# Scan towers: order of the preparation pieces, later products around two steps, 8 of 32 products on GpSimd

### What is the reference?

```python
def _ssm_dir(u, z, cw, cb, xw, dw, db, Al, Dv):
    uc = silu(causal_conv(u, cw, cb))
    dbl = einsum('bld,ed->ble', uc, xw)
    dtr, Bm, Cm = dbl[..., :R], dbl[..., R:R + N], dbl[..., R + N:]
    dt = softplus(einsum('blr,dr->bld', dtr, dw) + db)
    y = selective_scan(uc, dt, -exp(Al), Bm, Cm, Dv)   # h = exp(dt*A)*h + dt*u*B;  y = sum_n h_n*C_n + u*D
    return y * silu(z)

res = hid + res
u, z = split(rms(res, nw) @ ipw)
out = (_ssm_dir(u, z, forward) + reverse(_ssm_dir(reverse(u), reverse(z), backward))) @ opw
```

### Which lines change?

Three tables and two orders change. PLAN lets the convolutions (now cf and cb in turn) alternate with u, then z, in slots 4 to 15, where they stood in slots 8, 10 and 12 to 15; z2 moves from slot 11 to slot 14. POOLED has 8 steps instead of 6. Where step 19 or 27 is concerned, VectorE does the next scan ahead of the product: the order becomes scan 18, scan 19, product 18, scan 20, product 19, and scan 27, scan 28, product 27, product 28. TensorE does all pieces of a slot before it sums the last step's G, instead of the first piece only.

```diff
 PLAN = {
-    0: ["square", "scale"], 1: ["meansq", "kf0"], 2: ["o0", "xn"], 3: ["o1", "A"],
-    4: ["u0", "kf1"], 5: ["u1", "kf2"], 6: ["u2", "kb0"], 7: ["z0", "kb1"], 8: ["cf0", "kb2"], 9: ["z1"], 10: ["cf1"],
-    11: ["z2"], 12: ["cf2"], 13: ["cb0"], 14: ["cb1"], 15: ["cb2"], 17: ["silu"], 19: ["kD"],
+    0: ["square", "scale"], 1: ["meansq", "kf0"], 2: ["o0", "xn", "kb0"], 3: ["o1", "A"],
+    4: ["u0", "kf1"], 5: ["cf0", "kb1"], 6: ["u1", "kf2"], 7: ["cb0", "kb2"], 8: ["u2"], 9: ["cf1"], 10: ["z0"],
+    11: ["cb1"], 12: ["z1"], 13: ["cf2"], 14: ["z2"], 15: ["cb2"], 17: ["silu"], 19: ["kD"],
     20: ["xf"], 21: ["xb"], 22: ["df0", "df1"], 23: ["df2", "db0"], 24: ["db1", "db2"], 25: ["plus"],
     28: ["qf"], 29: ["qb"], 31: ["A>"],
 }
+POOLED = (6, 10, 14, 17, 20, 23, 26, 30)
 SPARES = (19, 27)
-POOLED = (6, 11, 16, 20, 23, 26)
+DUE = {n: [] for n in range(STEPS)}
+for _n in range(STEPS):
+    if _n not in POOLED:
+        DUE[_n + 1 if _n in SPARES or _n + 1 in SPARES else _n].append(_n)
...
@@ ScalarE, make_E
                 elif n == SPARES[0]:
+                    act.wait_ge(s["z_done"], 3 * b + 6)
                     act.wait_ge(s["conv_done"], 6 * b + 12)
@@ VectorE, step
                     dve.tensor_tensor_scan(out, h, w, 0.0, ALU.mult, ALU.add).then_inc(s["H_done"], 1)
-                    return
-                dve.tensor_tensor_scan(h, h, w, 0.0, ALU.mult, ALU.add).then_inc(s["H_done"], 1)
+                else:
+                    dve.tensor_tensor_scan(h, h, w, 0.0, ALU.mult, ALU.add).then_inc(s["H_done"], 1)
+                for k in DUE[n]:
+                    weigh(it, k)
+                if n == 0 and not first_window(it):
+                    gate(it - 1, blk + NB - 1)
+
+            def weigh(it, n):
...
@@ TensorE, window
                     here = [at for at in pieces(n, it, lay, blk) if mine(at[0])]
-                    for at in here[:1]:
+                    for at in here:
                         piece(*at)
                     if n > 0:
                         sum_up(it, lay, blk, n - 1)
...
-                    for at in here[1:]:
-                        piece(*at)
```

More of the change, by code:

```diff
@@ L250 @@
           if name in OUTS or name == "meansq" or name[0] in "uzcxd" and name != "xn"]
+CONVS = [name for name in PAIRED if name[0] == "c"]
 def towers(nc, B, p, depth):
@@ L608, in piece @@
                     c = int(name[2])
-                    act.wait_ge(s["conv_full"], 6 * b + 3 * d + c + 1)
+                    act.wait_ge(s["conv_full"], 6 * b + CONVS.index(name) + 1)
                     if c == 0:
@@ L676, in step @@
                     dve.tensor_tensor_scan(out, h, w, 0.0, ALU.mult, ALU.add).then_inc(s["H_done"], 1)
-                    return
-                dve.tensor_tensor_scan(h, h, w, 0.0, ALU.mult, ALU.add).then_inc(s["H_done"], 1)
+                else:
[5 more added lines that the diff above has]
+            def weigh(it, n):
+                g, q = STEPS * it + n, n // GROUP
                 wait(dve, s["sum_done"], g - RING + 1)
@@ L686, in step @@
                                   ALU.mult).then_inc(s["G_done"], 1)
-                if n == 0 and not first_window(it):
-                    gate(it - 1, blk + NB - 1)
             def gate(b, blk):
@@ L777, in piece @@
                     pe.wait_ge(s["u_done"], 3 * b + c + 1)
-                    pe.wait_ge(s["conv_diag"], lay * 6 + 3 * d + c + 1)
-                    to = claim_pair(name, blk, "conv_done", 6 * b + 3 * d + c + 1)
+                    pe.wait_ge(s["conv_diag"], lay * 6 + CONVS.index(name) + 1)
+                    to = claim_pair(name, blk, "conv_done", 6 * b + CONVS.index(name) + 1)
                     for j in range(4):
```

### What did one profiled run look like?

How to read it: one execution, slowest core, us unless ns; L and a number is a source line. 1 busy time by engine, 2 the same in 40 slices (tenths; PEclk the granted TensorE clock), 3 DMA queues, 4 the chain that set the end, 5 groups by cost and what they waited for, 6 DMA issues and landing times. The chain is left out here.

```text
span 20956.5 us, 187869 instructions
## 1 busy us (share of the span) xinstructions
PE 17636.4 (84%) x54582; PEld 9829.1 (47%) x54582; DVE 18375.8 (88%) x12567; ACT 12636.3 (60%) x25309; POOL 17153.9 (82%) x9478
## 2 busy tenths in 40 slices
PE   5567888888888888888888888888888888888879
PEld 2244444444444444444444444444444444444446
DVE  6847999999999999999999999999999999999942
ACT  4525666666666666666666666666666666666621
POOL 5727888888888888888888888888888888888820
PEclk6669999999999999999999999999999999999989
DMA  1103343333333333333333344443333334334310
GB/s 46 36 22 87 103 101 101 102 102 100 102 102 100 102 103 100 103 102 100 102 102 101 101 102 101 101 102 101 101 102 102 101 102 102 101 101 103 100 41 4
DMA packets 950634, 1930.77 MB, mean 92 GB/s; under 512 B 119772, under 2 KB 136296, under 8 KB 949064
## 3 DMA queue, kind: packets, MB, share of 16 engines
q1 hardware_dynamic: 949608, 1918.75, 35.4%
HBM read 1902.09 MB, written 16.22 MB: 92 GB/s over the span
## 5 line engine op out<-in xcount | busy, mean ns | idle before, releaser
L455 POOL TENSOR_TENSOR tw_W<-tw_dtu,tw_Bs 128x864 f32<-128x864 f32 x6144 | 12273.3, 2018 | 960.3 <-DVE tw_E L678 738.4
L741 PE MATMUL tw_y<-tw_G,ident 128*128 128x512 f32 (+1 forms) x24576 | 10260.7, 545 | 1974.2 <-DVE tw_G L683 1258.0
L557 ACT ACTIVATE tw_E<-tw_dt,tw_A 128x288 f32<-128x288 f32 x17280 | 7744.0, 492 | 3306.0 <-DVE tw_G L683 3260.1
L678 DVE TENSOR_TENSOR_SCAN tw_E<-tw_E,tw_W 128x864 f32<-128x864 f32 x4608 | 9002.5, 1954 | 668.8 <-ACT tw_E L557 602.0
L741 PEld LDWEIGHTS tw_y<-tw_G,ident 128*128 128x128 f32 x24576 | 4476.9, 192 | 6872.2 <-issue 3498.7
L683 DVE TENSOR_TENSOR tw_G<-tw_E,tw_Cs 128x864 f32<-128x864 f32 x4608 | 4875.4, 1058 | 594.0 <-DVE tw_E L678 31.3
L464 POOL TENSOR_TENSOR tw_G<-tw_G,tw_Cs 128x864 f32<-128x864 f32 x1152 | 2318.4, 2013 | 993.5 <-DVE tw_G L676 985.8
L782 PE MATMUL tw_pairs<-tw_upad,tw_diag 128*128 128x288 f32 x9216 | 2469.9, 410 | 1.4 <-ACT tw_ucz L614 1.4
L676 DVE TENSOR_TENSOR_SCAN tw_G<-tw_E,tw_W 128x864 f32<-128x864 f32 x1152 | 2244.2, 1948 | 9.4 <-ACT tw_E L557 8.3
L782 PEld LDWEIGHTS tw_pairs<-tw_upad,tw_diag 128*128 128x128 f32 x9216 | 1746.6, 190 | 642.7 <-issue 5.5
L614 ACT ACTIVATE tw_ucz<-tw_pairs,tw_vecs 128x288 f32<-128x288 f32 x1152 | 576.3, 500 | 1881.1 <-PE tw_pairs L782 1881.1
(11 more groups left out here) (235 smaller groups left out, 11869.7 us busy)
## 6 DMA issues: line engine op xcount, KB each, us to landing
tw_Bs<-tw_kept SPq DMA_DIRECT2D x3072, 288.0 KB, 4.5
tw_Cs<-tw_kept SPq DMA_DIRECT2D x3072, 288.0 KB, 3.7
fm_Bs<-fm_kept SPq DMA_DIRECT2D x64, 288.0 KB, 4.5
fm_Cs<-fm_kept SPq DMA_DIRECT2D x64, 288.0 KB, 3.7
tw_w_in<-in_t_w_in SPq DMA_DIRECT2D x24, 576.0 KB, 4.8
tw_kept<-tw_dbc SPq DMA_DIRECT2D x384, 36.0 KB, 2.6
em_x<-in_xT SPq DMA_DIRECT2D x4, 1728.0 KB, 7.9
tw_w_out<-in_t_w_out SPq DMA_DIRECT2D x24, 288.0 KB, 4.0
```

Of the source, the lines that this page charges most:

```text
L455: pool.tensor_tensor(W[:, n % RING, :].rearrange("p (c t) -> p c t", c=ND3), dtu[blk % 2][:, d, :].rearrange("p (c t) -> p c t", c=ND3), B ...
L557: last = act.activation(decay(n)[:, chunk(c)], dt[blk % 2][:, d, chunk(c)], ACT.Exp, scale=A[:, d, c, n % NST:n % NST + 1])
L678: dve.tensor_tensor_scan(h, h, w, 0.0, ALU.mult, ALU.add).then_inc(s["H_done"], 1)
L741: last = pe.matmul(y[:, lo:hi], B.ident[:], G[:, n % RING, lo:hi], start=False, stop=(n == STEPS - 1), skip_group_check=True)
```

### What were the times without the change?

| | before |
|---|---|
| time, median of 3 runs (lowest to highest) | 20957.81 us (20956.65 to 20963.94) |
| profiled execution: its own time / its span | 20958.34 us / 20956.5 us |
| VectorE busy | 18375.8 us (88%) |
| TensorE matmuls busy | 17636.4 us (84%) |
| GpSimd busy | 17153.9 us (82%) |
| ScalarE busy | 12636.3 us (60%) |
| busy from 8000 to 12000 us: VectorE / GpSimd / TensorE / ScalarE | 3726.91 / 3554.46 / 3479.23 / 2584.50 us |
| granted TensorE clock from 8000 to 12000 us | 0.99 of full speed |

### What happened to the run time?

The edit cost 1.3% of the run time.

The changed kernel takes 21221.01 us (median of 4 runs, 21219.46 to 21225.92), the kernel before 20957.23 us (4 runs): ratio 1.0126, 95% interval [1.0108, 1.0143], 264 us slower. The forecast was 20840 us, faster.

The account below looks back on a forecast made before the run. VectorE was taken to bound the tower, GpSimd close behind. A net gain of about 1.3 us a window x 191 = 250 us, less about 130 us for late B, gave 20957.8 - 250 + 130 = about 20840 us, range 20500 to 21060.

Parts of the forecast that it names:

- 250 us of gain from the ordinary windows: All windows: net gain of about 1.3 us a window, times 191, taken as 250 us.
- 130 us for the late load: DMA queue: z2 three slots later brings B about 8 us later, costing 4 to 8 us x 23.
- VectorE bounds the tower: Tower: a full step takes VectorE 3.08 us, one with GpSimd's product 1.96; GpSimd is close behind.
- about 5.3 us a window from its path: VectorE: 2.2 us from two products, 0.8 from scans ahead, 1.5 at step 17, 0.8 at step 24.
- ScalarE gives 1.0 back: Before step 21: ScalarE has less time for silu, an estimated 1.0 us a window lost.
- VectorE's wait for E at step 17: Step 17: the wait goes, since single convolutions no longer pile up on TensorE; 1.5 us a window.
- that at step 24: Step 24: the wait halves, as both d pieces precede the sum; 0.8 us a window.
- the scans ahead around steps 19 and 27: VectorE: a scan done ahead hides the pause between a scan and its product, an estimated 0.8 us.
- Product 30 on GpSimd ends 16 us after scan 26: End of window: product 30 stands behind three W, two dtu and another W, about 2.0 us each.
- VectorE waits 3.0 us for y: End of window: VectorE reaches the gate of y earlier and waits about 3.0 us.
- the 3.2 us for the last two sums: End of window: the sums of steps 30 and 31 add 3.2 us after product 30.
- The strongest way to the other side: GpSimd, 4.0 us a window more, bounds; no window gain, late B costs 130 us or more: 21090 us; slower 0.24.

Follow-up runs that it names:

- the first filler: The changed kernel with 22 throwaway matmuls of 256 columns on TensorE ahead of the sum of step 30: 21466.02 us, ratio 1.0242 to the kernel before.

### Why the prediction failed

It foretold a gain of 117 us (20840) and the kernel lost 264 us (21221). The mechanisms it named are there in the runs, but two terms of its sum were too small and turned the sign, and it left out what made the larger of them too small: TensorE's clock. Its 250 us of gain from the ordinary windows became none (250 us of the error), its 130 us for the late load became 229 (99 us), and some 35 us more stand in two windows of each layer (below). Together that is about the whole error of 381 us.

- *VectorE bounds the tower, and the change takes about 5.3 us a window from its path, of which ScalarE gives 1.0 back.* Right. With product 30 put back on VectorE and all else as changed, the ordinary window fell from 95.55 to 91.95 us, 3.6 us. The product put back costs VectorE about 1.1 us (its scan is 1.96 us long, a full step 3.08), so the change had freed some 4.7, against 5.3 - 1.0 = 4.3 foretold. The waits for E fell from 131.2 to 69.4 us in 4000 us. VectorE's wait for E at step 17 (1.47 us) went, one at step 21, behind ScalarE's silu, came in (0.99 us, 1.0 foretold), and that at step 24 shrank from 1.66 to 0.58. What the scans ahead around steps 19 and 27 gave (0.8 foretold) was not measured alone.
- *Product 30 on GpSimd ends 16 us after scan 26, and VectorE waits 3.0 us for y.* This step failed, by its size and by a cost put at nothing. The product did end 16.6 us after scan 26 (8060.3 to 8076.9), but the wait is 5.0 us. The forecast took the 3.2 us for the last two sums from a place where TensorE had waited 2.3 us at clock 1.00. Here it waits 5.99 us, the granted clock falls to 0.59 (mostly 1.2 GHz instead of 2.4), and the sums take 5.21. With 12 throwaway matmuls (5.3 us) in that wait the clock stayed at 1.00, the sums took 3.17 us, the wait was exactly the 3.0 foretold, and the kernel took 20889.3 instead of 21221.0 us: 332 us for the clock. The Trainium skill describes this under "TensorE: Matmul & The Clock Gate", section "HAM oscillation — how this bites in real kernels", for a loop whose matmuls wait for a DMA ahead of each tile: every tile then starts at the low clock. This trace agrees, with GpSimd in place of the DMA (0.59 after 5.99 us without work, 1.00 after 2.30).
- *The load of w_in, waiting for z2, holds B back and costs 4 to 8 us a layer, 130 us in all.* The mechanism is right and VectorE's first wait is what was foretold (5.31 us, "about 5"), the term is too small. Moving that load and its wait for z2 later in the queue, and nothing else, gave 229 us, 9.8 us a layer. The window of the stall is 9.4 us longer than its neighbours: behind the 5.31 us VectorE waits 0.88 us for ScalarE and 1.13 us for TensorE, and ahead of y*z 6.34 instead of 4.8. The two windows after it, 2.8 and 0.8 us longer, are not the load's: with the load later they are as long (98.37 and 96.29 us against 95.55). In the first of them GpSimd makes the next layer's diagonals, 7.8 us of work, and is busy 96.45 of 98.37 us. The prediction's sum has no term for that. With the load later the two windows together cost 2.9 us a layer, against 1.2 in the kernel before, and 23 times the difference, 39 us, is about the 35 us by which the kernel with the load later (20991.8) still exceeds the kernel before. That the diagonals are what makes them long is read from the trace, and no run shows it.
- *The strongest way to the other side: GpSimd becomes the bound through its 4.0 us more of work.* It named the outcome's direction and engine but not the cause. With the same eight products on GpSimd, the last of them at step 28 instead of 30, the kernel took 20589.0 us, 632 us less than changed. What counted was that one product stood last in a chain that closes the window, not the amount.

So the main cause is this: product 30 on GpSimd closes y late (3.0 us) and lets TensorE's clock fall (2.0 us), which costs VectorE 5.0 us in each of 191 windows and eats the whole gain of the change in the ordinary window (95.6 us against 95.55 before; 723 us back when VectorE does it). The late load then adds 229 us. Without both it takes 20312.1 us, 3.1% less than before. What each of the remaining parts (order of the pieces, scans ahead) is worth alone was not tried.

### What carries over to other kernels?

When work moves to a second engine, ask of each piece what closes behind it: the last product before an accumulator is read stands on the path, and two steps earlier the kernel took 632 us less with the same work on each engine. It was not free there either: left on VectorE it took 91 us less still. Ask too how long TensorE stands still for it; a duration read where it had waited 2 us did not hold behind a wait of 6 us. And when a piece moves in program order, look up who waits for it in the DMA queues: here one wait in front of one load kept every load behind it back, for 16 us.

### What was not expected of the hardware?

- A wait of 5.99 us was followed by 5.1 us at a granted clock of 0.59, where it had been 1.00 before the wait, and the same eight matmul instructions took 5.21 us instead of 3.17; 5.3 us of throwaway matmuls in the wait made the whole kernel 1.6% faster (21221.0 to 20889.3 us).
- A float32 matmul of 256 columns takes 0.44 us at clock 1.00 (22 of them 9.66 us, as 44 instructions), which made the first filler 3.7 us too long.
